# Layer 0 of a recommender: gathers written out, more of x kept in SBUF, action rows loaded further ahead

**Trace summary.** How to read it: one execution, slowest core, us unless ns; L and a number is a source line. 1 busy time by engine, 2 the same in 40 slices (tenths; PEclk the granted TensorE clock), 3 DMA queues, 4 the chain that set the end, 5 groups by cost and what they waited for, 6 DMA issues and landing times.

```text
span 1233.7 us, 12644 instructions
## 1 busy us (share of the span) xinstructions
PE 1036.5 (84%) x3575; PEld 480.8 (39%) x3590; DVE 680.1 (55%) x1103; ACT 530.0 (43%) x764; POOL 469.9 (38%) x429
## 2 busy tenths in 40 slices
PE   1676686887679987697789999799979999999996
PEld 0222222332222222234223332233337777777774
DVE  4233233432336664275999999997876434344342
ACT  0344343543344644264356776567762212212122
POOL 6777767777767777002930006920000000000000
PEclk9988888878889998898889998999989999999998
DMA  4999999979999999733113332222401112121210
GB/s 82 112 145 115 109 124 147 96 86 66 64 104 110 93 174 109 147 115 94 68 68 106 125 109 69 101 102 102 171 35 37 59 51 72 36 72 36 72 40 1
DMA packets 46050, 111.81 MB, mean 91 GB/s; under 512 B 13446, under 2 KB 16578, under 8 KB 46024
## 3 DMA queue, kind: packets, MB, share of 16 engines
q0 software_dynamic: 11520, 23.62, 30.6%
q1 hardware_dynamic: 32200, 79.49, 18.7%
q10 hardware_dynamic: 2304, 8.39, 1.7%
HBM read 87.15 MB, written 24.19 MB: 90 GB/s over the span
## 4 chain that ended last, share of the span: by engine, by line
PE 55%; DMA 14%; POOL 10%; issue 9%; DVE 7%; SPq 4%; ACT 1%; DVEq 0%; POOLq 0%; ACTq 0%
PE ps L638 19%; PE ps L511 10%; POOL work L404 10%; DMA work<-in_emb_item,ids_now 6%; PE ps L532 6%; PE ps L515 6%; PE ps L537 5%; PE ps L668 4%; DMA work<-session_x_T 3%; DMA act_rows<-small_ids 3%; PE ps L644 1%; DVE work L983 1%; DVE XH L1044 1%; DVE work L978 1%; DVE work L970 1%
## 5 line engine op out<-in xcount | busy, mean ns | idle before, releaser
L404 POOL DMA_INDIRECT work<-in_emb_item,ids_now x240 | 234.3, 976 | 84.4 <-issue 68.4
L511 PE MATMUL ps<-work,wx 128*128 128x512 f32 x400 | 217.1, 671 | 33.6 <-DMA work<-session_x_T 22.1
L970 DVE SCALAR_TENSOR_TENSOR work<-ps,bhh,XH 128x512 f32<-128x512 f32 x60 | 45.0, 751 | 218.7 <-ACT XH L736 205.0
L532 PE MATMUL ps<-h,wh 64*128 64x512 f32 x480 | 140.8, 664 | 25.6 <-DVE h L988 25.6
L537 PE MATMUL ps<-h,wh 128*128 128x512 f32 x240 | 140.6, 669 | 0.0
L511 PEld LDWEIGHTS ps<-work,wx 128*128 128x128 f32 x400 | 83.5, 215 | 133.2 <-issue 122.8
L638 PE MATMUL ps<-x_hi,w_lo 128*128 128x512 f32 x330 | 131.4, 398 | 1.7 <-DVE w_lo L1101 1.7
L638 PE MATMUL ps<-x_hi,w_hi 128*128 128x512 f32 x330 | 129.3, 392 | 0.0
L638 PE MATMUL ps<-x_lo,w_hi 128*128 128x512 f32 x330 | 129.1, 391 | 0.0
L503 PE MATMUL ps<-ident,work 128*128 128x128 f32 x240 | 45.1, 318 | 95.7 <-DMA work<-in_emb_item,ids_now 72.9
L515 PE MATMUL ps<-work,wx 128*64 128x512 f32 x400 | 112.6, 642 | 0.0
(11 more groups left out here) (161 smaller groups left out, 1561.5 us busy)
## 6 DMA issues: line engine op xcount, KB each, us to landing
work<-layer_h_T SPq DMA_DIRECT2D x60, 512.0 KB, 3.9
layer_h_T<-h SPq DMA_DIRECT2D x120, 128.0 KB
w1r<-in_w SPq DMA_DIRECT2D x16, 960.0 KB, 4.8
session_x_T<-work ACTq DMA_DIRECT2D x16, 512.0 KB
work<-session_x_T SPq DMA_DIRECT2D x16, 512.0 KB, 9.2
work<-in_emb_item,ids_now POOLq DMA_INDIRECT x240, 10.5
act_rows<-small_ids SPq DMA_DIRECT2D x60, 64.0 KB, 8.8
w2r<-in_w SPq DMA_DIRECT2D x17, 128.0 KB, 2.1
```

Of the source, the lines that this page charges most:

```text
L404: pool.indirect_dma_start(dst, None, table, bass.IndirectOffsetOnAxis(ap=idx.bitcast(U32), axis=0)).then_inc(done, 16)
L511: nc.tensor.matmul(ps_rz[f][:, c, :], wx[l][:, f, 0:2, :].rearrange("p g n -> p (g n)"), x[f][:, cols], start=True, stop=False, skip_group ...
L532: last = nc.tensor.matmul(ps_rz[f][:, c, :], wh[l][rows, 0, :], h[rows, old, c, :], start=False, stop=True, skip_group_check=True)
L970: V.scalar_tensor_tensor(t_buf[:, c, :], ps_hn(c, own), bhh[:, l, 2:3], r[l][:, c, :], ALU.add, ALU.mult)\
```

**Old kernel.**

| | us |
|---|---|
| median of 3 runs | 1234.56 (1233.85 to 1237.69) |
| profiled execution, its own time | 1235.52 |
| its span in the trace | 1233.7 |
| PE busy, POOL busy (share of the span) | 1036.5 (84%), 469.9 (38%) |
| one gather on POOL, 312 of 360 at | 0.94 busy, 0.30 idle before it |
| half step of layer 0 when nothing waits (chain, products with x at 385.00 and 390.48) | 5.48 |
| half step of layer 1 (chain, 809.86 and 814.70) | 4.84 |
| DMA engines' busy share, 100 to 200 / 300 to 400 / 440 to 480 / 520 to 560 us | 0.99 / 0.95 / 0.97 / 0.32 |

**Computes.**

```python
# 1024 sessions of 30 items; x(t) = [item embedding(128), action embedding(128)]
pre = jnp.einsum('bti,gi->btg', x, wih) + bih
def step(h, p):                                   # H = 64
    r = sigmoid(p[:, :H] + h @ whh[:H].T + bhh[:H])
    z = sigmoid(p[:, H:2*H] + h @ whh[H:2*H].T + bhh[H:2*H])
    n = tanh(p[:, 2*H:] + r * (h @ whh[2*H:].T + bhh[2*H:]))
    return (1 - z) * n + z * h
fwd = gru_dir(x, ...); bwd = gru_dir(x[:, ::-1], ...)[:, ::-1]
# two such bidirectional layers, max over time -> session feature;
# max over 10 gathered past items; 9 more features; products of features;
# batch norm, dense 1920 -> 1852, second-order rows, batch norm, dense 1920 -> 256, logit
```

**Modification.** Ids are read in place and GpSimd's gather loop, SyncE's and VectorE's loops of layer 0 are written out. Pairs 6 to 14 are kept, 6 pairs are stored and loaded back, each to its own freed tile, nine steps ahead of its use. Action rows have four slots and are loaded four steps ahead. The one-hot and the action table take 128 rows, the second direction's from row 64, so the products with them are 64-row tiles instead of 32-row ones; the n-gate's action product comes ahead of its x products. The small tables' parts have their own semaphores and are placed after the first action rows.

```diff
-KEPT = 8
+KEPT = 6
-LOOP = 6
+LOOP = 4
-            onehot = gb("onehot", [64, 2, B], BF16)
-            act_rows = gb("act_rows", [64, 2, B], BF16)
+            onehot = gb("onehot", [P, 2, B], BF16)
+            act_rows = gb("act_rows", [P, 4, B], BF16)
...
+        kept[6], kept[7] = [[xs[:, par, f, :] for f in range(2)] for par in range(2)]
...
+        def step_x(S):
+
+            j = T - 1 - S
+            return pair_x(S if S < PAIRS else (j if j >= KEPT else PAIRS - 1 - (S - FROM_DRAM)))
...
+            def load_x(S):
+
+                x = step_x(S)
+                sp.dma_start(x[0], xT_dram[S]).then_inc(s_xback[S - FROM_DRAM], 16)
+                sp.dma_start(x[1], xT_dram[T - 1 - S]).then_inc(s_xback[S - FROM_DRAM], 16)
+
+            def load_actions(S):
+
+                slot = S % 4
+                sp.dma_start(act_rows[0:32, slot, :], small_dram[S].partition_broadcast(32)).then_inc(s_ar[slot], 16)
+                sp.dma_start(act_rows[64:96, slot, :], small_dram[T - 1 - S].partition_broadcast(32))\
+                    .then_inc(s_ar[slot], 16)
...
-            with sp.Fori(0, OWN // 2) as i:
-                for u in range(2):
-                    S = i * 2 + u
+            for S in range(T):
+                if S + 4 < T:
                     sp.wait_ge(s_oh, S + 1)
-                    load_actions(S + 2, u)
-                    store_h(S, 1 - u)
...
-                    sp.wait_ge(s_px, S * 2 + 2)
-                    sp.sem_inc(s_tick_sp, 1)
-                    load_x(S + 1, (u + 1) % 2)
-                    sp.wait_ge(s_oh, S + 1)
-                    load_actions(S + 2, u)
-                    store_h(S - 1, u)
...
+                    load_actions(S + 4)
                 store_h(S, (S + 1) % 2)
+                if S == PAIRS:
+                    for i in range(2):
+                        sp.wait_ge(s_xd[i], 32 * (KEPT // 2) + 1)
+                if PAIRS <= S < PAIRS + KEPT:
+                    load_x(S - PAIRS + FROM_DRAM)
...
-                nc.gpsimd.tensor_copy(ids_now[:, slot, :], ids_ok[:, bass.ds(j * (2 * BT), 2 * BT)]).then_inc(s_now, 1)
-                pool.wait_ge(s_now, j + 1)
-                pool.sem_inc(s_tick_pool, 1)
+            for j in range(PAIRS):
                 for q in range(4):
-                    if not first:
+                    if j >= 2:
                         pool.wait_ge(s_t, (j - 2) * 4 + q + 1)
-                        pool.sem_inc(s_tick_pool, 1)
                     half, f = q // 2, q % 2
                     for b in range(4 * half, 4 * half + 4):
-                        gather(ring[:, par, f, b, :], ids_now[:, slot, f * BT + b:f * BT + b + 1], d["emb_item"],
-                               s_gath[par][q])
+                        gather(ring[:, j % 2, f, b, :], col(2 * j + f)[:, b:b + 1], d["emb_item"], s_gath[j % 2][q])
...
+                if l == 0:
+                    nc.tensor.matmul(ps_xn[:, c, :], act_tab[:, 1, :], onehot[:, par, cols], start=True, stop=False,
+                                     skip_group_check=True)
                 for f in range(2):
                     last = nc.tensor.matmul(ps_xn[f * H:(f + 1) * H, c, :], wx[l][:, f, 2, :],
-                                            x[f][:, cols], start=True, stop=(l == 1),
-                                            skip_group_check=True)
+                                            x[f][:, cols], start=(l == 1), stop=True, skip_group_check=True)
                 if l == 0:
-                    nc.tensor.matmul(ps_xn[:, c, :], act_tab[:, 1, :], onehot[:, par, cols], start=False,
-                                     stop=True, skip_group_check=True)
                     for f in range(2):
-                        last = nc.tensor.matmul(ps_rz[f][:, c, :], act_tab[32 * f:32 * f + 32, 0, :],
-                                                onehot[32 * f:32 * f + 32, par, cols], start=False, stop=False,
-                                                skip_group_check=True)
+                        rows = slice(f * H, (f + 1) * H)
+                        last = nc.tensor.matmul(ps_rz[f][:, c, :], act_tab[rows, 0, :], onehot[rows, par, cols],
+                                                start=False, stop=False, skip_group_check=True)
```

More of the change, by code:

```diff
@@ L70, in rec_kernel @@
         ones = sb("ones", [P, 1])
-        cmp_act = sb("cmp_act", [2 * 32, 1])
+        cmp_act = sb("cmp_act", [P, 1])
         cmp_emb = sb("cmp_emb", [ROWS, 1])
@@ L80, in rec_kernel @@
         act_T = sb("act_T", [P, V_ACT])
-        act_tab = sb("act_tab", [64, 2, 2 * H], BF16)
+        act_tab = sb("act_tab", [P, 2, 2 * H], BF16)
         emb_s = sb("emb_s", [V_SMALL, 2, P])
@@ L97, in rec_kernel @@
         ids_ok = sb("ids_ok", [P, NCOL * BT], I32)
-        ids_now = sb("ids_now", [P, 4, 2 * BT], I32)
         other = sb("other", [P, B])
@@ L122, in rec_kernel @@
             h = gb("h", [P, 2, C, CW])
-            gb("unused", [P, B + 12 * P])
-            onehot = gb("onehot", [64, 2, B], BF16)
-            act_rows = gb("act_rows", [64, 2, B], BF16)
+            gb("unused", [P, 12 * P])
+            onehot = gb("onehot", [P, 2, B], BF16)
+            act_rows = gb("act_rows", [P, 4, B], BF16)
             E = gb("E", [P, 6, BT, P])
@@ L172, in rec_kernel @@
         part = XH[0:V_ACT, 5, 0:3 * 6 * H // 2].bitcast(BF16).rearrange("p (k n) -> p k n", k=3)
-        emb_rest = XH[0:30, 9, 0:2 * 2 * P].rearrange("p (k e n) -> p k e n", k=2, e=2)
-        emb_part = XH[0:30, 10, 0:3 * P].bitcast(BF16).rearrange("p (k e n) -> p k e n", k=3, e=2)
+        emb_rest = XH[0:30, X_SESS, 0:2 * 2 * P].rearrange("p (k e n) -> p k e n", k=2, e=2)
+        emb_part = XH[0:30, X_SESS, 4 * P:7 * P].bitcast(BF16).rearrange("p (k e n) -> p k e n", k=3, e=2)
         feat_rows = XH[:, 6, 0:B // 2].bitcast(BF16)
@@ L194, in rec_kernel @@
         s_tabps = sem("act_table_product")
-        s_now = sem("pair_ids_copied")
+        s_embp, s_embt = sem("emb_table_parts_split"), sem("emb_table_placed")
         s_gath = [[sem(f"quarter{q}_gathered{i}") for q in range(4)] for i in range(2)]
@@ L203, in rec_kernel @@
         s_xs = [sem(f"step_x_loaded{i}") for i in range(2)]
-        s_ar = [sem(f"step_actions_loaded{i}") for i in range(2)]
+        s_xback = [sem(f"stored_x_back{i}") for i in range(KEPT)]
+        s_ar = [sem(f"step_actions_loaded{i}") for i in range(4)]
         s_oh = sem("onehot_built")
@@ L320, in _ @@
             sp.wait_ge(s_small, 16)
-            load_actions(0, 0)
-            load_actions(1, 1)
+            for S in range(2):
+                load_actions(S)
+            sp.wait_ge(s_tabps, 2)
+            for k in range(3):
+                for f in range(2):
+                    rows, o = slice(64 * f + 10 * k, 64 * f + 10 * k + 10), 3 * H * f
+                    sp.dma_start(act_tab[rows, 0, :], part[:, k, o:o + 2 * H]).then_inc(s_parts, 16)
+                    sp.dma_start(act_tab[rows, 1, f * H:(f + 1) * H], part[:, k, o + 2 * H:o + 3 * H])\
+                        .then_inc(s_parts, 16)
+            for S in range(2, 4):
+                load_actions(S)
+            sp.wait_ge(s_embp, 1)
+            for t in range(NS):
+                sp.dma_start(emb_tab[32 * t:32 * t + V_SMALL, :, :], emb_part[:, :, min(t, 1), :]).then_inc(s_embt, 16)
             for k in range(NS):
@@ L334, in _ @@
             sp.dma_start(w2r[:, 2], d["w2"][:, MT]).then_inc(s_w2[2], 16)
-            with sp.Fori(0, OWN // 2) as i:
-                for u in range(2):
-                    S = i * 2 + u
+            for S in range(T):
+                if S + 4 < T:
                     sp.wait_ge(s_oh, S + 1)
-                    load_actions(S + 2, u)
-                    store_h(S, 1 - u)
[L341 to L349, removed]
-                    sp.wait_ge(s_oh, S + 1)
[L351 to L357, removed]
-                    sp.wait_ge(s_px, S * 2 + 2)
-                    sp.sem_inc(s_tick_sp, 1)
-                    load_x(S + 1, (u + 1) % 2)
-                    sp.wait_ge(s_oh, S + 1)
-                    load_actions(S + 2, u)
-                    store_h(S - 1, u)
-            sp.wait_ge(s_px, 2 * (T - 2) + 2)
-            load_x(T - 1, 1)
-            for S in range(T - 3, T):
-                store_h(S, (S + 1) % 2)
+                    load_actions(S + 4)
+                store_h(S, (S + 1) % 2)
+                if S == PAIRS:
[3 more added lines that the diff above has]
+                    load_x(S - PAIRS + FROM_DRAM)
             for c in range(C):
@@ L405, in gather @@
                                         bass.IndirectOffsetOnAxis(ap=idx.bitcast(U32), axis=0)).then_inc(done, 16)
-            def gather_pair(j, par, slot, first=False):
-                nc.gpsimd.tensor_copy(ids_now[:, slot, :], ids_ok[:, bass.ds(j * (2 * BT), 2 * BT)]).then_inc(s_now, 1)
-                pool.wait_ge(s_now, j + 1)
-                pool.sem_inc(s_tick_pool, 1)
+            for j in range(PAIRS):
```

(53 more changed lines are left out.)

**Outcome.** The kernel now needs 1.2% less time.

The kernel after takes 1219.62 us (1218.42 to 1225.22) against 1234.96 us before on the same chip, a ratio of 0.9881 with a 95% interval of 0.9846 to 0.9917. That is 15 us gained where 45 were forecast, and the time lies above the range. The profiled execution took 1218.42 us, with a span of 1216.6.

What follows compares the result with a forecast made beforehand. GpSimd and the DMA engines it feeds pace layer 0 up to the last pair's gather; then waits hold back TensorE. 1234.6 - 14 (id copies) - 47 (waits) + 17 (returning) = 1190 us, 8 times in 10 between 1172 and 1211.

Steps and rivals of the forecast that it cites:

- GpSimd's gathers would be issued earlier without the copies of the ids: Layer 0 up to the last pair's gather: id copy and wait cost about 0.93 us a pair; fifteen pairs make 14 us.
- the last one would land as much earlier, near 329: Last pair's gather, before issued at 325.99 and landed 17.32 us later, should land near 329.
- its rival: Late h stores make all sixteen steps take 15 us, DMA paces the gathers: about 1250 us; chance of slower 0.04.
- action rows four steps ahead and x nine steps ahead would cover their latencies: Late layer 0: loads this early remove four waits for action rows and x, 47 us net of work hidden under them.
- 17 us would come back through h stores: Late layer 0: h buffers rewritten 22 us after their store, transfers taking 18 to 25 us; charged 17 us.
- the free steps 175 us: Last gather's landing to first feature product: sixteen steps, half the first already begun, need about 175 us at 10.96 each.
- the forecast for the stretch from landing to features: Late layer 0, 222 us before: 47 us of waits gone, 17 us charged back.
- the queue of SyncE, with 1 MB of x between stores, would delay them: Late layer 0: SyncE's queue puts 1 MB of x between h stores in six steps; part of the 17 us charge.
- nothing was to be counted for 64-row tiles: TensorE's one-hot products in layer 0: 64-row products stream the same 512 columns, so no gain was counted.
- layer 1 and the dense part are untouched: After layer 0: layer 1 and the dense part were claimed unchanged, with no term in the sum.

**Why the prediction was wrong.**

The main cause: the sixteen DMA engines have no room for the earlier transfers that the change asks for. They were 0.88 to 0.99 busy in the stretches from 100 to 490 us before and 0.94 to 0.97 after, and the change takes little traffic off them, 4 of 112 MB. It makes transfers start earlier, but the waits come back at whichever transfer is next needed. The runs show it. With four buffers for h, the waits for h stores (52.9 us in the kernel after on the same chip) were gone, 41.5 us of waits for action rows stood in their place, and the time was 1216.9 us against 1220.6, inside the intervals. Traffic left out did bring time. With the late gathers left out, the engines were 0.39 busy from 340 to 490 us, an h store landed in 2.5 us and the kernel took 1185.9 us; with x neither stored nor read back it took 1182.9 us. These two are single executions, on a chip where the kernel before took 1244.2 us and the one with four h buffers 1237.7. What stays open is how a store's delay divides between its flight and its turn in SyncE's queue, which issued for 67.5 of the 70 us from 380 to 450 after, and for 26.4 with the late gathers left out.

- That GpSimd's gathers would be issued earlier without the copies of the ids: right, 12.5 us of the 14. That the last one would land as much earlier, near 329: wrong. It landed at 338.5, 4.8 us earlier, because it was in flight for 25.0 instead of 17.3 us. With the x stores left out it landed at 332.9 us, with them at 350.4 on the same chip, though issued within 1.4 us: what the DMA engines carry beside the gathers decides how long the last one flies. The prediction kept the old flight and named the DMA engines' pace only in its rival. This step is 9 of the 30 us between forecast and result.
- That action rows four steps ahead and x nine steps ahead would cover their latencies: right for the steps as they ran, no wait for them was left from 300 to 560 us. It wasn't so for faster steps: with four h buffers 41.5 us of waits for action rows came back.
- That 17 us would come back through h stores, which land 18 to 25 us after their issue while a buffer is rewritten after 22: this is the step that failed. The wait came at the transfer named, but the term was mis-sized. The prediction gave the free steps 175 us; the stretch took 212.0, so 37 came back. Stores on the chain were in flight for 21 to 30 us, and VectorE waited 54.1 us for them. The two buffers were not what made it so, since four left the time where it was. I sized the term from the latencies of the kernel before, in which the steps asked for less at a time. After, the engines moved 135 GB/s from 340 to 490 us instead of 119, and the median load of action rows took 14.5 us to land instead of 8.8. The right question was not how far ahead a load is asked for, but what room the engines had left.
- Net of the two (47 us of waits gone, 17 back), the forecast for the stretch from landing to features was 30 us of gain, and 10.5 were measured. That is 20 of the 30 us between forecast and result.
- That the queue of SyncE, with 1 MB of x between stores, would delay them: a smaller part at most. With x loaded from ScalarE's queue (and ScalarE's late loop written out) the waits for h stores stayed at 58.1 us, and the kernel was 10.2 us faster than the kernel after on the same chip; which of the two edits did that isn't shown.
- That nothing was to be counted for 64-row tiles: wrong in the trace, small in the time. A free half step fell from 5.48 to 5.18 us, but with the 32-row tiles and the old order of products put back the kernel was slower by only 1.9 us, inside the intervals.
- That layer 1 and the dense part are untouched: right, from the first feature product to the end it takes 667.9 us before and 666.1 after.

**What to carry to other kernels.**

Where a trace shows the DMA engines over 0.9 busy for hundreds of microseconds and steps that wait for transfers, expect an earlier load or a deeper buffer to move the wait to another transfer, as four h buffers did here, and first ask what traffic can be left out or put where the engines are idle (before, they were a third busy from 520 us on; no run here tried to move any). The busy share alone is no measure of the wait: without x it stayed at 0.95, and the kernel was over 50 us faster than the one with four h buffers on that chip. Size a latency by the load that the changed kernel will make, not by the load of the one in hand. And where the landing lags the issue by 20 us, don't count an earlier issue in full: 12.5 us gave 4.8 here.

**What was not expected of the hardware.**

TensorE's half step got shorter by 0.30 us although every product has as many columns as before. The timelines of TensorE for one half step without waits, first before, then after (start us, us, line, operation):

```profile
528.42 1.88 PE L511 MATMUL ps<-work,wx 128*128 128x512 f32 x4
530.23 1.08 PE L515 MATMUL ps<-work,wx 128*64 128x512 f32 x4
531.24 0.39 PE L519 MATMUL ps<-onehot,act_tab 64*128 64x512 bf16 x1
531.56 0.39 PE L522 MATMUL ps<-onehot,act_tab 32*128 32x512 bf16 x2
531.87 1.13 PE L532 MATMUL ps<-h,wh 64*128 64x512 f32 x4
532.93 1.12 PE L537 MATMUL ps<-h,wh 128*128 128x512 f32 x2
533.90 1.88 PE L511 MATMUL ps<-work,wx 128*128 128x512 f32 x4
```

```profile
493.76 1.88 PE L485 MATMUL ps<-work,wx 128*128 128x512 f32 x4
495.48 0.38 PE L489 MATMUL ps<-onehot,act_tab 128*128 128x512 bf16 x1
495.79 1.08 PE L492 MATMUL ps<-work,wx 128*64 128x512 f32 x4
496.80 0.39 PE L497 MATMUL ps<-onehot,act_tab 64*128 64x512 bf16 x2
497.02 1.02 PE L506 MATMUL ps<-h,wh 64*128 64x512 f32 x4
497.98 1.12 PE L511 MATMUL ps<-h,wh 128*128 128x512 f32 x2
498.94 1.88 PE L485 MATMUL ps<-work,wx 128*128 128x512 f32 x4
```

From the start of the two small one-hot products to the end of the 64-row h products it is 1.44 us before (531.56 to 533.00) and 1.24 after (496.80 to 498.04), and the products with x before them start 0.09 us closer to the next one (1.72 instead of 1.81). After, the tile shapes change less often: one-hot and h products are both 64-row tiles. The Trainium skill, "TensorEngine Tiling (Array Packing)", section "Key Properties", says that changing the tiling mode drains TensorE; the two timelines agree, but order and tile height changed together, and no run here parts them.

Chips differ here. In the kernel with four h buffers the gathers took 33.1% of a span of 1232.2 us on one chip, 408 us of all sixteen engines' packet time, and 31.0% of 1219.7, 378 us, on the other; the kernel took 1237.7 and 1216.9 us. Even its ratio to the kernel before on the same chip differs, 0.9961 and 0.9822, with intervals that lie apart, so only runs on one chip are compared.

The granted clock of TensorE was 0.87 of full speed from 340 to 490 us after and 0.93 before, with the engine busy for 113.15 us of that stretch instead of 127.80. Part of the time lost to a wait was so lost again in slower products. After the last long wait for an h store, for which TensorE had stood idle for 10.73 us, four products with h took more than twice as long as in the next half step (chain, start us, us):

```profile
484.75 2.08 PE ps L506 x4
...
492.01 0.86 PE ps L506 x4
```

From 484 to 489 us the granted clock was 0.55, for the most part the lower of its two levels (1.2 GHz), and from 489 to 494 us 1.00 (2.4 GHz).
